# The first attention's side jobs follow a written plan by visit, with evictions placed ahead of sums

**Profiler page.** The page is one execution under the profiler, slowest core; times in us unless marked ns, Lnnn a source line. Parts: engine busy times, 40 slices in busy tenths (PEclk is TensorE's granted clock), DMA queues, the critical chain, the costliest instruction groups (busy, mean ns, idle before and its releaser), DMA issues.

```text
span 1770.0 us, 35714 instructions; the slowest of 8 cores (1719.4 to 1770.0 us)
## 1 busy us (share of the span) xinstructions
PE 1448.8 (82%) x11723; PEld 725.6 (41%) x11723; DVE 1099.0 (62%) x1841; ACT 1067.7 (60%) x1725; POOL 443.8 (25%) x455
## 2 busy tenths in 40 slices
PE   3798999998778978886898797888888978888970
PEld 1332333333212334564663344544444434655620
DVE  5577888887566676432337626887776964333357
ACT  1698999999999634121222667999996841221200
POOL 3200000000000031565644710000000215555451
PEclk9899999999888987999998899999999979898985
DMA  8675425533809322989865626566420127688688
GB/s 214 103 102 72 54 44 72 66 52 52 136 25 203 40 94 59 303 255 313 265 222 179 195 80 114 108 138 138 109 73 13 55 78 266 225 296 266 233 261 332
DMA packets 85728, 261.42 MB, mean 148 GB/s; under 512 B 24078, under 2 KB 28430, under 8 KB 77360
## 3 DMA queue, kind: packets, MB, share of 16 engines
q0 software_dynamic: 49376, 151.94, 38.2%
q1 hardware_dynamic: 33776, 98.81, 17.6%
q10 hardware_dynamic: 2400, 8.40, 1.2%
HBM read 339.59 MB, written 76.62 MB: 235 GB/s over the span
## 4 chain that ended last, share of the span: by engine, by line
PE 45%; ACT 16%; issue 14%; DVE 11%; DMA 10%; POOL 2%; another core or an unknown queue 1%; ACTq 0%; DVEq 0%; SPq 0%; POOLq 0%
PE psB L974 8%; ACT arC L1552 6%; PE psA L1161 6%; PE psB L1175 6%; PE psA L1057 4%; DMA xnT<-w_b,widx 4%; PE psA L1138 3%; PE psB L982 2%; ACT xn_tok L1552 2%; ACT arC L1482 2%; PE psA L1241 2%; PE psB L1057 2%; DMA arA<-ys,arC 2%; PE psB L1010 2%; DMA arC<-w_b,widx 1%
## 5 line engine op out<-in xcount | busy, mean ns | idle before, releaser
L1509 ACT ACTIVATE arD<-psA,b1all 128x128 bf16<-128x128 f32 x312 | 89.2, 368 | 338.4 <-PE psA L1161 204.3
L1947 DVE COPY arA<-psB 128x1024 f32<-128x1024 f32 x78 | 95.5, 1225 | 232.8 <-PE psB L1175 191.3
L974 PE MATMUL psB<-xnT,arC 128*128 128x512 bf16 x768 | 201.5, 393 | 16.2 <-DVE arA L1704 10.8
L1552 ACT ACTIVATE arC<-psA 128x1024 bf16<-128x1024 f32 (+1 forms) x216 | 200.8, 1012 | 8.8 <-PE psA L1315 5.5
L2078 DVE TENSOR_TENSOR arD<-arC,arA 128x1024 bf16<-128x1024 bf16 (+3 forms) x240 | 141.0, 608 | 49.5 <-ACT arC L1552 48.1
L1482 ACT ACTIVATE arC<-psA 128x1024 f32<-128x1024 f32 x153 | 161.8, 1080 | 2.2 <-PE psA L1061 1.7
L1057 PE MATMUL psA<-arA 64*128 64x512 bf16 x342 | 127.4, 396 | 26.9 <-ACT arC L1482 10.3
L1315 PE MATMUL psA<-arA,arC 64*128 64x512 bf16 (+3 forms) x640 | 109.9, 351 | 44.8 <-ACT arC L1552 28.6
L1161 PE MATMUL psA<-arA,xnT 128*128 128x128 bf16 x1664 | 109.3, 221 | 30.0 <-issue 18.3
L1332 PE MATMUL psB<-arC,arD 128*128 128x65 bf16 x2176 | 116.3, 195 | 5.5 <-DVE xnT L2063 3.8
L974 PEld LDWEIGHTS psB<-xnT,arC 128*128 128x128 bf16 x768 | 65.4, 100 | 118.9 <-issue 66.4
(11 more groups left out here) (382 smaller groups left out, 3204.8 us busy)
## 6 DMA issues: line engine op xcount, KB each, us to landing
ys<-arA SPq DMA_DIRECT2D x78, 512.0 KB
stream<-x SPq DMA_DIRECT2D x32, 512.0 KB, 10.3
w_b<-W_t POOLq DMA_DIRECT2D x16, 1024.0 KB, 18.2
stream<-out_ln_b POOLq DMA_DIRECT2D x16, 512.0 KB, 9.3
arA<-tbl SPq DMA_DIRECT2D x8, 1024.0 KB, 7.5
out<-stream ACTq DMA_DIRECT2D x16, 512.0 KB
arC<-w_inT_t POOLq DMA_DIRECT2D x24, 256.0 KB, 5.1
xn<-arA SPq DMA_DIRECT2D x24, 256.0 KB, 2.3
```

The lines of the kernel that those rows point to most:

```text
L974: mm = e.matmul(ps, wring[:, j % 4, kk, :], xnT[:, kk, ts(lsub, 512)], start=(kk == 0), stop=(kk == 7))
L1509: i = e.activation(hd[:, j % 2, m, :], psA[:, (j % 2) * 512 + m * 128: (j % 2) * 512 + m * 128 + 128], AF.Gelu, bias=b1all[:, TILE[j], m:m ...
L1552: e.activation(eslot[r % 4][:, :, a:512], sbank(n)[:, :, a:512], AF.Exp, bias=-CSTAB, scale=0.125).then_inc(sm["b_exp"], 1)
L1947: e.tensor_copy(ysb[:, j % 4, :], psB[:, (j % 2) * 1024:(j % 2) * 1024 + 1024]).then_inc(sm["f_yev"], 1)
```

**Old kernel.**

- median of 3 runs: 1766.48 us (1760.18 to 1773.71)
- the profiled execution: 1771.51 us
- span of its slowest core (core 1), which the rows show: 1770.0 us
- spans of cores 0 to 3: 1749.3, 1770.0, 1756.5, 1767.9 us
- spans of cores 4 to 7: 1729.6, 1719.4, 1735.9, 1722.0 us
- mean granted clock of TensorE: 0.928 to 0.939 of full speed
- first exponential of the loop starts, last one starts (core 1): 79.7 us, about 602 us
- TensorE, VectorE, ScalarE, GpSimd busy over the span: 82%, 62%, 60%, 25%

**Task.**

```python
x = x + attn_a(layernorm(x))     # x: (8, 2048, 1024)
x = x + ffn(layernorm(x))
x = x + attn_b(layernorm(x))
x = x + ffn(layernorm(x))

def attn_a(x):
    x_proj = (x @ w_in.T + b_in).reshape(b, l, h, -1)     # h = 16 heads
    q, k, v = jnp.split(x_proj, 3, axis=-1)
    att = jnp.einsum('blhd,bmhd->blmh', q, k) * scale
    att = jax.nn.softmax(att, axis=2)
    opt = jnp.einsum('blmh,blhd->blhd', att, v).reshape(b, l, d)
    return opt @ w_out.T + b_out

# position table of attn_b (computed during attn_a)
h = silu(layernorm(pos @ pb_w0 + pb_b0))
h = silu(layernorm(h @ pb_w1 + pb_b1))
h = h @ pb_w2 + pb_b2
```

**Modification.** The function that places jobs is replaced by a written table. A row of it is a pair (pairs 2 to 4 share one), "/" parts its 32 visits, "q2<4" says that job q2 is done up to its fourth eighth in this visit, and "q2" that it is finished. Letters are: w and x the value projections of this pair, q, k, v the projections of the next pair, a the first position product, t transposes, m the second position product, r and s the quotients, o the output projection. A job with "^" is evicted by VectorE one visit earlier in its order, behind the other work of that visit and ahead of its sum. The statistics of the position network and its norms are put in a list, of which two or three entries are taken in every fourth visit, the one whose sum ScalarE does. Two of the four value projections of pair 7 move from pair 6 into the first visits of pair 7. In pair 6 two Q projections stand ahead of the ratio job and of the transposes, and the rest of Q and K in the visit of the Silu. The output projection inside pair 7 starts one visit earlier and adds its seven products in the order 3, 4, 5, 6, 0, 1, 2, with a wait of its own for weights 3 to 5.

```diff
@@ -344,79 +344,104 @@
     PBLK = [range(0, 2), range(2, 5), range(5, 8), range(8, 11),
             range(11, 14), range(14, 16)]
-    def pair_jobs(p):
-        q, k, v = ([("proj", p + 1, 4 * j + i) for i in range(4)]
-                   for j in range(3))
-        one = [("l1", b, i) for b in (PBLK[p] if p < 6 else ())
-               for i in range(2)]
-        if p == 0:
-            first = [("proj", 0, 8 + i) for i in range(4)]
-            return first + q[:2] + one[:1] + q[2:] + k[:1] + one[1:2] + (
-                k[1:3] + one[2:3] + k[3:] + v[:2] + one[3:] + v[2:])
-        ratio = [("ratio", p - 1, 0)]
-        old = [("spread", p - 1, i) for i in range(4)]
-        turn = [("tr", b, 0) for b in PBLK[p - 1]]
-        if p == 6:
-            two = [("l2", i, 0) for i in range(4)]
-            return (ratio + turn + q + k + two[:1] + old[:1] + two[1:2]
-                    + old[1:2] + two[2:3] + old[2:3] + two[3:] + old[3:] + v)
-        return (one[:1] + ratio + one[1:2] + q[:1] + old[:1] + q[1:2]
-                + turn[:1] + one[2:3] + old[1:2] + q[2:3] + turn[1:2] + q[3:]
-                + old[2:3] + one[3:4] + turn[2:] + k[:1] + old[3:] + k[1:2]
-                + one[4:5] + k[2:] + v[:1] + one[5:] + v[1:])
     BURST = 14
-    def pair_plan(p):
-        if p == 7:
-            out = [(5, ("ratio", 6, 0), (0, 1))]
-            out += [(9 + 2 * i, ("spread", 6, i), (0, 1)) for i in range(4)]
-            return out + [(16 + 3 * i + h, ("out", 7, i), (4 * h, 4 * h + 4))
-                          for i in range(16) for h in range(2)]
-        parts = {"ratio": 1, "spread": 1, "tr": 2}
-        cost = {"ratio": 3, "spread": 4, "tr": 3}
-        first = {"ratio": 4, "spread": 8, "tr": 9, "l2": 18}
-        if p == 6:
-            first["tr"], first["spread"] = 5, BURST + 3
-        units = [(job, 8 * i // parts.get(job[0], 4),
-                  8 * (i + 1) // parts.get(job[0], 4))
-                 for job in pair_jobs(p) for i in range(parts.get(job[0], 4))]
-        weight = [cost.get(job[0], 4) for job, _, _ in units]
-        ahead = 149 if p == 6 else 0
-        step = (62 if p < 6 else 60 - BURST - 2) / (sum(weight) - ahead)
-        out, at = [], 0.0
-        for (job, a, b), w in zip(units, weight):
-            at = max(at, first.get(job[0], 0))
-            if p == 0 and job[0] == "l1":
-                at = max(at, 20)
-            if p == 6 and job[0] == "proj" and job[2] < 8:
-                out.append((BURST + job[2] // 4, job, (a, b)))
-                at = max(at, BURST + 2)
-            else:
-                out.append((min(int(at), 63), job, (a, b)))
-                at += w * step
-        return out
-    A_PLAN = [[] for _ in range(512)]
+    PLAN = [
+        ("w0<5/w0 w1<2/w1<7/w1 w2<4/w2 w3<1/w3<6/w3 q0<3/q0/q1<5/"
+         "q1 a0<2/a0<7/a0 q2<4/q2 q3<1/q3<6/q3 k0<3/k0/a1<5/"
+         "a1 k1<2/k1<7/k1 k2<4/k2 a2<1/a2<6/a2 k3<3/k3/v0<5/"
+         "v0 v1<2/v1<7/v1 a3<4/a3 v2<1/v2<6/v2 v3<3/v3"),
+        ("^q0<5/^q0 ^q1<2/^q1<7/^q1 ^a0<4/^a0/^t0 q2<3/q2/^q3<5/"
+         "^q3 ^k0<2/^k0<7/^k0 ^r0/^s0 ^a1<4/^a1 ^a2<1/^a2<6/"
+         "^a2 s1 ^k1<2/^k1<7/^k1 a3<4/a3 ^k2<1/^k2<6/^k2 s2 ^k3<2/"
+         "^k3<7/^k3 v0<4/v0 ^a4<1/^a4<6/^a4 ^s3 ^t1/v1<5/v1 v2<2/"
+         "v2<7/v2 a5<4/a5/^v3<5/^v3"),
+        ("^q0<5/^q0 ^q1<2/^q1<7/^q1 ^a0<4/^a0/^t0 q2<3/q2/^q3<5/"
+         "^q3 ^k0<2/^k0<7/^k0 ^r0/^s0 ^a1<4/^a1 ^a2<1/^a2<6/"
+         "^a2 s1 ^k1<2/^k1<7/^k1 a3<4/a3 ^k2<1/^k2<6/^k2 s2 ^k3<2/"
+         "^k3<7/^k3 v0<4/v0 ^a4<1/^a4<6/^a4 ^s3 ^t1/t2 v1<3/v1/"
+         "v2<5/v2 ^a5<2/^a5<7/^a5 v3<4/v3"),
+        ("^q0<4/^q0/q1<4/q1/q2<4/q2/t0 ^q3<2/^q3<6/^q3 ^r0/k0<5/"
+         "k0 ^k1<2/^k1<7/^k1 s0/^s1 a0<4/a0 ^a1<1/^a1<6/^a1 ^k2<3/"
+         "^k2/s2 ^a2<4/^a2 ^a3<1/^a3<6/^a3 k3<3/k3/^v0<5/^v0 ^t1/"
+         "t2 ^v1<2/^v1<7/^v1 v2<4/v2/v3<5/v3 s3/"),
+        ("q0<4/q0/q1<4/q1/r0/t0/t1 q2<4/q2 q3 k0 k1 k2 k3//m0<4/"
+         "m0/m1<4/m1/m2<4/m2/s0/m3<4/m3/s1/v0<4/v0/s2/v1<4/v1/s3//"
+         "/////"),
+        ("x2<4/x2/x3<4/x3 r0/s0/s1/s2 s3/o0<4/o0 o1<1/o1<6/"
+         "o1 o2<4/o2 o3<1/o3<6/o3 o4<3/o4/o5<5/o5 o6<2/o6/o7<5/"
+         "o7 o8<2/o8<7/o8 o9<4/o9 o10<2/o10<7/o10 o11<4/o11 o12<1/"
+         "o12<6/o12 o13<3/o13/o14<6/o14 o15<3/o15")
+    ]
+    def plan_job(p, w):
+        k, i = w[0], int(w[1:])
+        if k == "w":
+            return ("proj", p, 8 + i)
+        if k in "qkv":
+            return ("proj", p + 1, 4 * "qkv".index(k) + i)
+        if k == "x":
+            return ("proj", p, 8 + i)
+        if k == "a":
+            return ("l1", PBLK[p][i // 2], i % 2)
+        if k == "t":
+            return ("tr", PBLK[p - 1][i], 0)
+        if k == "m":
+            return ("l2", i, 0)
+        if k == "o":
+            return ("out", 7, i)
+        return ({"r": "ratio", "s": "spread"}[k], p - 1, i)
+    A_PLAN = [[] for _ in range(256)]
     A_ENDS = [[] for _ in range(256)]
+    A_EARLY = [[] for _ in range(256)]
     A_HEAD = [("proj", 0, 4 * j + i) for i in range(4) for j in range(2)]
     A_JOBS = list(A_HEAD)
     for p_ in range(8):
-        for at_, job_, part_ in pair_plan(p_):
-            A_PLAN[64 * p_ + at_].append((job_, part_))
-            if part_[0] == 0:
-                A_JOBS.append(job_)
-            if part_[1] == 8 or part_ == (0, 1):
-                A_ENDS[32 * p_ + at_ // 2].append(job_)
+        done_ = {}
+        for at_, jobs_ in enumerate(
+                PLAN[(0, 1, 2, 2, 2, 3, 4, 5)[p_]].split("/")):
+            for w_ in jobs_.split():
+                name_, _, to_ = w_.strip("^").partition("<")
+                job_, to_ = plan_job(p_, name_), int(to_ or 8)
+                from_ = done_.get(job_, 0)
+                if from_ == 0:
+                    A_JOBS.append(job_)
+                A_PLAN[32 * p_ + at_].append((job_, (from_, to_)))
+                done_[job_] = to_
+                if to_ == 8 and w_[0] == "^":
+                    A_EARLY[32 * p_ + at_ - 1].append(job_)
+                elif to_ == 8:
+                    A_ENDS[32 * p_ + at_].append(job_)
     A_TAIL = [("ratio", 7, 0)] + [("spread", 7, i) for i in (3, 2, 0, 1)]
     A_JOBS += A_TAIL
     A_INDEX = {x: k for k, x in enumerate(A_JOBS)}
     assert len(A_INDEX) == len(A_JOBS)
-    assert [x for e_ in A_ENDS for x in e_] == A_JOBS[8:-5]
+    assert [x for v_ in range(256) for x in A_ENDS[v_] + A_EARLY[v_]
+            ] == A_JOBS[8:-5]
     A_PROJ_ITEM = [A_INDEX[("proj", j // 3, (j % 3) * 4 + 3)]
                    for j in range(24)]
+    A_REST = [[] for _ in range(256)]
+    rest_ = []
+    for v_ in range(256):
+        p_ = v_ // 32
+        rest_ += [("stats", b_, i_) for kind_, b_, i_ in
+                  (A_EARLY[v_ - 1] if v_ else []) + A_ENDS[v_]
+                  if kind_ == "l1"]
+        if v_ % 32 == 2 and 1 <= p_ <= 6:
+            rest_ += [("norm", b_, 0) for b_ in PBLK[p_ - 1]]
+        if v_ % 4 == 3:
+            n_ = 2 if p_ < 6 else 3
+            A_REST[v_], rest_ = rest_[:n_], rest_[n_:]
+    assert not rest_
     L2_END = next(v for v in range(256) if ("l2", 3, 0) in A_ENDS[v])
     def by_act(v):
@@ -803,7 +828,7 @@
             if p == 5:
                 e.dma_start(woa[:, a:a + 3, :],
                             WoutT[a:a + 3].rearrange("a p c -> p a c")
-                            ).then_inc(sm["d_aw"], 16)
+                            ).then_inc(sm["d_wo35"], 16)
                 cast(6)
                 e.wait_ge(sm["p_texp"], 1)
                 e.wait_ge(sm["p_mask"], 1)
@@ -1006,9 +1031,10 @@
                                   RhT[:, p % 2, :], start=True, stop=True)
             else:
                 lt, dc = i // 2, i % 2
-                for pp in range(part[0], min(part[1], 7)):
+                for kk in range(part[0], min(part[1], 7)):
+                    pp = (3, 4, 5, 6, 0, 1, 2)[kk]
                     e.matmul(ps, vT[:, pp, ts(lt)], woa[:, pp, ts(dc, 512)],
-                             start=(pp == 0), stop=False)
+                             start=(kk == 0), stop=False)
                 if part[1] == 8:
                     mm = e.matmul(ps, ones1[:], boutR[0:1, ts(dc, 512)],
                                   start=False, stop=True)
@@ -1049,8 +1075,10 @@
             if v % 32 == 0:
                 e.wait_ge(sm["a_pj"], A_INDEX[("proj", p, 7)] + 1)
                 e.wait_ge(sm["d_swap"], 64 * (p + 1))
+            if v == 7 * 32 + 7:
+                e.wait_ge(sm["d_wo35"], 16)
             if v == 7 * 32 + 8:
-                e.wait_ge(sm["d_aw"], 80)
+                e.wait_ge(sm["d_aw"], 64)
             for half in range(2):
                 if 2 * v + half >= 3:
                     e.wait_ge(sm["a_exp"], 2 * v + half - 2)
@@ -1062,8 +1090,8 @@
                          qswap(p)[other, ts(qt)],
                          kswap(p)[other, ts(half, 512)],
                          start=True, stop=True).then_inc(sm["a_qk"], 1)
-            for x, part in A_PLAN[2 * v] + A_PLAN[2 * v + 1]:
```

(39 more changed lines are left out.)

**Predicted.** ScalarE was taken to set the first attention's pace, so only its idle time, some 16 us, could return. Terms of 3, 3, 2 and 1 us sum to about 9: 1766.5 - 9 gives 1758 us, 8 in 10 between 1746 and 1771.

**Effect.** The kernel needs nearly the same time, 0.39% less.

The kernel after takes 1758.36 us (median of 20 executions, lowest 1747.76) against 1771.09 us for the kernel before in the same 20 rounds. Some executions of either kernel run slower, with a lower granted clock on one half of the chip; with those left out the ratio is 0.9961, 95% interval 0.9942 to 0.998, so the kernel became faster by 0.39%, which is 6.9 us of 1771 (3.5 to 10.3). It was forecast at 1758 us.

What follows compares the result with a forecast made beforehand.

Steps and rivals of the forecast that it cites:

- Only idle time of ScalarE can come back: First attention: no work is removed, so only ScalarE's standstill can be given back, some 16 us on the profiled core.
- Pair 1: about 3 us from early evictions and kept back statistics: Pair 1: ScalarE's waits of 1.55 and 1.49 us, behind TensorE's waits for evictions, shorten; about 3 us back.
- Pair 6: 3 us from two projections ahead of the transposes: Start of pair 6: ScalarE waits 1.93 and 1.38 us behind transposes waiting for the late norm; projections placed first give 3 us.
- Pair 7: 2 us from its values in the first visits and the split weight wait: Pair 7: ScalarE's 2.01 us wait, after TensorE's weight wait and products at the lower clock, is met; 2 us back.
- Even eighths trim 1 us of the rest: First attention's smaller ScalarE gaps, 0.3 to 0.93 us each: jobs placed in even eighths take 1 us off them.
- The strongest way to a slower kernel: VectorE waits for a TensorE job and its sum comes late: Early evictions ahead of sums stall ScalarE about 0.3 us in some 50 visits: 15 us, 1781 us; over 1% slower 0.06.
- The following stages take what they took: Stages behind the first attention start when it ends and keep their length; no change in their time.

**Why the prediction was right, and where its terms were off.**

The forecast was 1758 us, 9 us less than before, within 1%. The kernel measured 1758.36 us, and by the ratio of the comparable executions it gained 6.9 us (3.5 to 10.3). That the forecast meets the median to 0.4 us is luck: it started from 1766.5 us for the kernel before, whose median over 20 executions came to 1771.09 us. The cause of the gain: ScalarE's exponentials set the length of the first attention's loop, and the change cut the time in which ScalarE stands still there, from 17.3 to 10.8 us in the mean of the cores. The loop fell from 524.5 to 516.5 us, on every core.

*Only idle time of ScalarE can come back.* Right in the main. Of the 8.0 us, 6.6 are its idle time before exponentials. The rest is time that a wait costs beside itself: exponentials that follow without a wait start 0.90 us apart, though each takes 1.02 us, and that overlap is lost at each wait, of which there were 26 to 30 per core before and 21 after. That this makes up all of the 1.4 us is not shown.

*Pair 1: about 3 us from early evictions and kept back statistics.* Right in size: 65.6 to 62.5 us on the cores whose clock stayed at full speed, 3.9 us less in the mean of the cores. It was the early evictions. With them taken out the pair took 66.2 us; with statistics and norms put back at once it took 62.9. Before, an eviction stood behind a sum that waits for ScalarE and takes 1.2 us, TensorE waited 1.77 us for the free bank, and ScalarE 1.55 us for TensorE. Now that wait is 0.73 us. The page "PSUM — Partial Sum Buffer" of the Trainium skill, in the section "Engine vs sequencer instructions", says that the queues of ScalarE, VectorE and GpSimd are strict first in, first out. The trace agrees: in the kernel without early evictions TensorE was through with a job at about 233.5 us, and its eviction started at 234.59 us, where the sum ahead of it ended.

*Pair 6: 3 us from two projections ahead of the transposes.* Right: 86.3 to 83.0 us in the mean of the cores. Two waits of TensorE for the norm, 1.78 and 1.57 us, are gone, the transposes take 0.62 us instead of 1.01, and the kernel with pairs 6 and 7 as before has the same two waits again and takes 86.7 us in pair 6. That two value projections left pair 6 is not the reason: with them put back it took 82.9 us.

*Pair 7: 2 us from its values in the first visits and the split weight wait.* This step missed. The pair gave 0.6 us in the mean of the cores. Its values do keep TensorE's clock up in its first 10 us (0.75 to 0.91 of full speed, against 0.50 with the values in pair 6), but the last 13 us of pair 6 that they left run at 0.54 to 0.64 instead of 0.88 to 0.94, and the first four products of the values take 1.89 us instead of 1.04. The step looked at what TensorE would gain in pair 7 and not at what it lost in pair 6. With the values back in pair 6 the loop took 514.8 us, 1.7 us less; since one and the same order of jobs in pairs 6 and 7 took 145.1 to 148.4 us, from core to core and kernel to kernel, with the clock, it is not shown which place is better. The wait for the weights (0.99 us) is gone, but not by the split alone: with the split kept and pairs 6 and 7 otherwise as before, TensorE waited 0.98 us.

*Even eighths trim 1 us of the rest.* Wrong as a statement on positions. Positions alone cost: the table without early evictions and without kept back statistics has a loop of 538.7 us and made the kernel 1.2% slower than before. Only pairs 0 and 5 are shorter by positions alone, by 0.9 and 1.6 us. In the full change these two keep their gain, pairs 2 to 4 are 0.6 to 0.9 us longer each than before, with three waits of about 0.45 us in each, and the net of the five pairs is a gain of 0.3 us.

*The strongest way to a slower kernel: VectorE waits for a TensorE job and its sum comes late.* It did not happen in this change, where ScalarE waits for a sum once, 0.3 us, but it is real. With all jobs of pairs 1 to 5 evicted early from their old places, VectorE waited 39.6 and 22.1 us for TensorE, ScalarE waited for a sum 20 times, 8.9 us in all, and the loop took 527.2 us, 2.7 more than before. The estimate of that risk was 15 us.

So the sum of 9 us stands against 8.0 us of loop: 3 and 3 us came to 3.9 and 3.3, 2 us of pair 7 to 0.6, and 1 us of the rest to 0.3. *The following stages take what they took* is not shown: behind the loop cores 0 to 3 were 27 to 49 us shorter and cores 4 to 7 were 23 to 33 us longer in the profile of after, 6 us less in the mean of the eight. The whole kernel's 6.9 us can therefore hold a share that is not the loop's; why the halves of the chip changed places stays open.

**What to carry to other kernels.**

Where one engine sets the pace, count its idle time first: it bounds what any new order can give, and each large wait can be followed back to the queue position that made it. In an in-order queue an eviction that frees a buffer belongs ahead of work that waits for the pace-setting engine, but only once its own producer is done: the early evictions were worth 17 to 19 us on the new plan, while on the old one, together with the kept back statistics, pairs 1 to 5 took 321.5 us instead of 312.6 on core 5. Look also at the stretch that a job is moved out of: the seven visits left empty here ran at a granted clock of 0.54 to 0.64 of full speed, and the jobs behind them began at it. And before a microsecond or two in one part is put down to an edit there, read that part in other kernels that leave it as it is: one and the same pair 7 took 62.0 to 65.0 us here.

**What the runs showed of the hardware.**

A short wait of TensorE can cost more than itself, and the same wait need not. The kernel before shows both in pair 1. On cores 1 and 2 TensorE waited 1.77 us for the same bank, behind the same work, and then ran the same six products (first core 1, then core 2):

```profile
...
154.69 1.47 PE L974 MATMUL psB<-xnT,arC 128*128 128x512 bf16 x6
...
```

```profile
...
155.08 2.29 PE L974 MATMUL psB<-xnT,arC 128*128 128x512 bf16 x6
...
```

The granted clock of pair 1 was 1.00 on core 1 and 0.95 on core 2, and the pair took 65.6 and 68.3 us. Cores 3, 4, 5 and 7 went the way of core 1 and core 6 that of core 2. The program is the same on all, so where the clock fell it cost 2.7 us. In the kernel without early evictions, after a wait of 1.65 us, five products took 2.32 us instead of 1.25, and over pairs 1 to 4 of core 5 the mean granted clock was 0.95 to 0.97 of full speed in the two kernels without early evictions and 1.00 in the kernel after; ScalarE then waited a second time, 0.94 us. The page "TensorE: Matmul & The Clock Gate" of the Trainium skill, in the section "What's actually happening", has the array's clock at one of two levels, 1.2 or 2.4 GHz, by how busy the array has been. The lengths here agree with two levels: four products take 1.04 us or 1.89 us, five 1.25 us or 2.32 us, and lengths between, as 1.71 us for four, stand where the clock rose on the way.
